# Weighted sums in half blocks, one in each unit, and a rewritten drain of the attention loop

## The chip, the cores and the metric

The program runs on all eight cores of one Trainium2 chip. The sixteen sequences are split two to a core, and the cores exchange nothing. The time of a run is the time of the slowest core in device microseconds. Of the engines, PE is TensorE (matrix products), ACT is ScalarE (functions), DVE is VectorE (reductions and elementwise work), POOL is GpSimd, and SP issues most of the transfers.

## The reference, cut to what matters

```
x = x + 0.5 * ffn(layernorm(x))                 # first
x = x + attention(layernorm(x))                 # att: 16 heads of 8 dimensions, 512 tokens
x = x + 0.5 * ffn(layernorm(x))                 # second

attention: scores = einsum('bhqd,bhkd->bhqk', q, k) * (1 / sqrt(16))
           attn   = softmax(scores)
           out    = einsum('bhqk,bhkd->bhqd', attn, v)   then the output projection
ffn:       w2t(gelu(w1t(x) + b1)) + b2          # weights rounded to -1, 0, 1
```

## The kernel before, in words

A core holds two sequences, A and B, of 512 tokens by 128 numbers. First both go through the first feed-forward part and the projections. Then comes the attention loop, which holds most of the time, and last the output projection and the second feed-forward part. The end of sequence A's work is mixed into the last turns of the loop.

The attention loop works by **groups** of four heads. There are eight groups (four for A, then four for B), and a group has eight **units**, so 64 units in all, numbered from 0. Units 0 to 3 of a group belong to one pair of heads, units 4 to 7 to the other. A unit is 128 queries (for the row maxima) or 128 keys (for the probabilities) of a pair, and s = 0, 1 picks one head of the pair. It goes through these steps:

- `score` (L733): two matmuls, one per head, give 128 queries by 512 keys in one of two double banks `s_pair`. The two use different halves of the array's rows. DVE reduces them to row maxima (`reduce_scores`, L554) and frees the double bank (`s_used`).
- Once the four units of a pair are reduced, POOL splits the maxima (`split_max`), PE turns them (`turn_max`, L749), ACT copies them out (`max_out`, L428) and SP sends them into `q_rows` (`load_max`, L225), where they act as extra rows of the contraction.
- `shifted` (L760), LEAD = 9 units later: for each head one matmul gives 128 keys by 512 queries of score minus maximum, in one bank of a ring. ACT takes the exponential of the bank into `probs` (L420) and frees it (`bank_used`). The ring has three banks, `st_bank`; the turned maxima take a place in it too. A new entry of the ring waits until the entry three places earlier is read.
- `weighted` (L778): for one key block of a group, four matmuls (one for each head, each in its own 32 columns of the array, so they run side by side) multiply V with 512 columns of `probs` and add up in the bank `shared`. These operands are fp32, and the trace has two instructions for each such matmul. Before the change a whole block stands in units 6, 8, 10 and 12, counted from the group's first unit, and none in the units between.
- `o_out` (L435): ACT copies `shared` out after the last block; `turn_o` (L786) transposes it, and `scale` (L561, L563) divides by the row sums on DVE.

Each engine runs its instructions in the order in which the program wrote them. The order on PE is the loop over k at the kernel's end (L843 on): in turn k it issues `turn_max` if one is due, the two `shifted` of unit k - 9, `score` of unit k, and then a `weighted` block or `turn_o` if one is due. On ACT the order is that of the list `ring`, with `o_out` put between two exponentials. For k = 64 to 72 there are no scores left; that stretch is called the drain here. In it A's attention output is turned (L803), projected (L809), normalised on DVE and POOL and turned again (L605), and spare matmuls (`keep_warm`, L647) fill PE.

## Time and profile before

| | |
|---|---|
| time, median of 3 runs | 174.06 us (173.77 to 180.53) |
| the profiled execution | 174.47 us, span 172.7 us on the slowest core, 171.1 to 172.7 over the eight |
| PE busy | 150.6 us, 87% |
| PE weight loads | 77.8 us, 45% |
| DVE busy | 112.8 us, 65% |
| ACT busy | 102.2 us, 59% |
| POOL busy | 44.7 us, 26% |
| chain that ended last | PE 66%, ACT 11%, DVE 9% |

A busy share counts time in which an instruction of the engine is in flight. On PE and ACT neighbouring instructions overlap, so the start-to-start distance says what one costs where an engine works without waiting, and the duration says when its result is there. A row of the timeline merges neighbours of the same kind, with their number behind an x.

### The profile page before, as it was taken

To read this page: it belongs to the slowest core of one execution; us is meant where nothing else is said; L and a number is where in the kernel's file an instruction comes from. 1 tells how busy PE (TensorE), PEld (TensorE's weight loads), DVE (VectorE), ACT (ScalarE), POOL (GpSimd) and SP (SyncE) were. 2 spreads that over 40 slices of the span, in tenths; PEclk is the share of its full clock that TensorE was granted. 3 is DMA by queue.
4 is the path that set the end of the run, shared out by engine and by line. 5 is a ranking of instruction groups with operands and counts; after the bars stand their busy time and mean duration, and the time that the engine had idled before them with its cause. 6 is when DMAs were issued, how large, how long until landed. Compare 5 with 4: busy or idle time off the path is not lost.

```text
span 172.7 us, 2575 instructions; the slowest of 8 cores (171.1 to 172.7 us)
## 1 busy us (share of the span) xinstructions
PE 150.6 (87%) x865; PEld 77.8 (45%) x865; DVE 112.8 (65%) x180; ACT 102.2 (59%) x198; POOL 44.7 (26%) x70
## 2 busy tenths in 40 slices
PE   5268998998999998998998989989989897999792
PEld 5165887653544333333333333332433351358782
DVE  0387474766889987878878878878788242146411
ACT  3112581474657877768768678678687566545150
POOL 8685997761033210000000000000000013000500
PEclk9999999999999999999999999999999999999999
DMA  4910000243022121211210220000000000000011
GB/s 131 221 40 0 0 4 2 55 103 85 2 62 61 38 70 40 63 37 34 61 47 18 64 55 12 0 2 6 0 2 2 0 6 0 2 0 2 4 61 61
DMA packets 4310, 6.26 MB, mean 36 GB/s; under 512 B 1096, under 2 KB 1576, under 8 KB 4296
## 3 DMA queue, kind: packets, MB, share of 16 engines
q1 hardware_dynamic: 4008, 5.56, 12.9%
q10 hardware_dynamic: 288, 0.52, 1.4%
q8 instruction: 7, 0.11, 0.3%
q14 instruction: 7, 0.06, 0.1%
HBM read 1.64 MB, written 0.52 MB: 13 GB/s over the span
## 4 chain that ended last, share of the span: by engine, by line
PE 66%; ACT 11%; DVE 9%; issue 4%; POOL 4%; DMA 4%; ACTq 0%; POOLq 0%
PE shared L778 19%; PE st_bank L760 17%; ACT probs L420 9%; PE s_pair L733 6%; PE s_pair L647 6%; DVE xn L472 4%; DMA res<-in_x 4%; PE st_bank L631 3%; POOL rstd L269 2%; PE s_pair L786 2%; PE st_bank L749 2%; DVE stats L459 2%; PE shared L637 1%; PE st_bank L678 1%; PE shared L641 1%
## 5 line engine op out<-in xcount | busy, mean ns | idle before, releaser
L554 DVE TENSOR_REDUCE row_max<-s_pair 128x2 f32<-128x1024 f32 x64 | 77.3, 1226 | 16.7 <-PE s_pair L733 16.3
L420 ACT ACTIVATE probs<-st_bank 128x512 f32<-128x512 f32 x128 | 67.4, 603 | 20.7 <-PE st_bank L760 20.5
L760 PE MATMUL st_bank<-q_rows,k_rows 64*128 64x512 f32 x128 | 42.0, 469 | 7.1 <-ACT probs L420 7.1
L778 PE MATMUL shared<-probs,v_aug 128*32 128x512 f32 x256 | 34.1, 604 | 1.3 <-issue 1.3
L733 PE MATMUL s_pair<-k_rows,q_rows 64*128 64x512 f32 x128 | 35.0, 436 | 0.0
L760 PEld LDWEIGHTS st_bank<-q_rows,k_rows 64*128 64x128 f32 x128 | 16.7, 183 | 30.0 <-ACT probs L420 23.1
L314 POOL CAST m_stage<-row_max 128x8 fp32r<-128x8 f32 x16 | 3.0, 189 | 84.0 <-DVE row_max L554 84.0
L733 PEld LDWEIGHTS s_pair<-k_rows,q_rows 64*128 64x128 f32 x128 | 14.6, 185 | 5.0 <-issue 5.0
L631 PE MATMUL st_bank<-w_t,h 128*128 128x128 f32 x128 | 15.7, 277 | 0.2
L631 PEld LDWEIGHTS st_bank<-w_t,h 128*128 128x128 f32 x128 | 14.9, 192 | 1.5 <-ACT h L352 1.0
L647 PE MATMUL s_pair<-x_hi,w_t 128*128 128x512 f32 x37 | 15.0, 470 | 0.3 <-DVE row_max L554 0.3
L352 ACT ACTIVATE h<-s_pair,const 128x512 f32<-128x512 f32 x16 | 9.7, 689 | 7.3 <-PE s_pair L619 7.3
L269 POOL TENSOR_TENSOR rstd<-var_eps,minus_half 128x4 f32<-128x4 f32 x6 | 6.2, 1025 | 26.4 <-DVE var_eps L466 26.3
L472 DVE TENSOR_SCALAR xn<-res,mean_var,rstd 128x128 f32<-128x128 f32 x20 | 7.8, 526 | 4.9 <-POOL rstd L269 4.9
L778 PEld LDWEIGHTS shared<-probs,v_aug 128*32 128x32 f32 x256 | 5.1, 107 | 12.0 <-ACT probs L420 7.0
L647 PEld LDWEIGHTS s_pair<-x_hi,w_t 128*128 128x128 f32 x37 | 6.1, 188 | 8.7 <-issue 7.1
L459 DVE BATCH_NORM_STATS2 stats<-res 128x6 f32<-128x128 f32 x24 | 5.2, 280 | 7.3 <-DMA res<-in_x 7.1
L428 ACT ACTIVATE m_turned<-st_bank 16x128 f32<-16x128 f32 x16 | 4.3, 266 | 8.7 <-PE st_bank L749 8.7
L488 DVE SCALAR_TENSOR_TENSOR res<-st_bank,res 128x512 f32<-128x512 f32 x4 | 2.7, 686 | 6.5 <-PE st_bank L631 6.5
L561 DVE RECIPROCAL inv_sum<-s_pair 128x16 f32<-128x16 f32 x7 | 1.8, 257 | 7.9 <-PE s_pair L786 7.9
L653 PE MATMUL shared<-ones 128*128 128x128 f32 x20 | 5.0, 436 | 1.9 <-POOL ident L265 1.9
L614 PE MATMUL s_pair<-x_hi,w_t 128*128 128x512 f32 x16 | 5.6, 479 | 0.8 <-ACT x_hi L347 0.8
(104 smaller groups left out, 140.2 us busy)
## 6 DMA issues: line engine op xcount, KB each, us to landing
q_rows<-q_parts SPq DMA_DIRECT2D x28, 64.0 KB, 2.0
k_rows<-k_parts SPq DMA_DIRECT2D x28, 64.0 KB, 2.0
h<-in_w ACTq DMA_DIRECT2D x2, 256.0 KB, 7.4
res<-in_x SPq DMA_DIRECT2D x2, 256.0 KB, 7.1
out<-res SPq DMA_DIRECT2D x2, 256.0 KB, 2.1
const<-in_consts SPq DMA_DIRECT2D x1, 451.5 KB, 8.9
q_rows<-m_turned SPq DMA_DIRECT2D x16, 8.0 KB
probs<-in_select SPq DMA_DIRECT2D x1, 128.0 KB, 8.7
```

Of the source, the lines that this page charges most:

```text
L269: e.tensor_tensor(rstd[:, b, :], var_eps[:, b, :], minus_half[:, :], ALU.pow).then_inc(norm[b].step, 1)
L352: e.activation(h[:, b, f, :], h_bank(f), ACT.Gelu, bias=b1_c[:, f:f + 1]).then_inc(ffn[b].h_ready, 1)
L420: e.activation(probs[:, v % PROB_SLOTS, kt, s, :], ring_bank(n)[:, :], ACT.Exp, scale=SCALE)\
L459: i = e.bn_stats(stats[:, b, j, :], res[:, b, j, :])
L472: i = e.tensor_scalar(xn[:, b, j, :], res[:, b, j, :], mean_var[:, b, j, 0:1], rstd[:, b, j:j + 1], ALU.subtract, ALU.mult)
L554: e.tensor_reduce(row_max[:, v % 2, :, t], score_bank(n)[:, :, :], AX.X, ALU.max).then_inc(s_used, 1)
L614: e.matmul(h_bank(f), w1_t[:, f * P:(f + 1) * P], x_hi[:, b, :], start=True, stop=False)
L631: i = e.matmul(bank[:, j * D:(j + 1) * D], h[:, b, f, j * P:(j + 1) * P], w2_t[:, f, :], start=(f == 0 and j == 0), stop=(f == FT - 1), sk ...
L647: e.matmul(bank, w1_t[:, 0:P], x_hi[:, B, :], start=True, stop=True)
L733: i = e.matmul(score_bank(n)[:, s, :], q_rows[rows, g, hh, t * P:(t + 1) * P], k_rows[rows, g, hh, :], start=True, stop=True)
L760: e.matmul(ring_bank(n)[:, :], k_rows[rows, g, hh, kt * P:(kt + 1) * P], q_rows[rows, g, hh, :], start=True, stop=True).then_inc(bank_fill ...
L778: i = e.matmul(shared[VW * n:VW * n + VW, :], v_aug[:, b, kt, GROUP * c + n, :], probs[:, slot, kt, s, :], start=(kt == 0), stop=(kt == T ...
```

## The change: what it does

Three things change.

1. `weighted` can do half a block: the same four matmuls over 256 of the 512 queries. In the loop a block becomes two halves in two neighbouring units: block n of a group in units 5+2n and 6+2n. Every unit then has one half. `o_out` moves from unit 13 (after its first exponential) to unit 12 (after its second).
2. In the turns with `turn_max` the second `shifted` stands behind the scores, and the scores are issued in the order s = 1, 0.
3. The drain is written out by hand. From unit 55 on the ring has five banks: the three of `st_bank` and the two halves of `s_pair[1]`. The `shifted` matmuls stand ahead of the whole `weighted` blocks, the last maxima are turned into `s_pair[0]` and copied out by DVE, and the spare matmuls between are gone.

The places in the order of PE. In the loop, before, units 13 and 14 of a group (here u = 53 and 54; `s_pair<-k_rows` are scores, `st_bank<-q_rows` are `shifted`):

```order
L749 MATMUL st_bank0<-ident,m_stage 16x128
L760 MATMUL st_bank1<-q_rows,k_rows 128x512
L760 MATMUL st_bank2<-q_rows,k_rows 128x512
L733 MATMUL s_pair1<-k_rows,q_rows 128x512 x2
L760 MATMUL st_bank0<-q_rows,k_rows 128x512
L760 MATMUL st_bank1<-q_rows,k_rows 128x512
L733 MATMUL s_pair0<-k_rows,q_rows 128x512 x2
L778 MATMUL shared<-probs,v_aug 32x512 x4
L786 MATMUL s_pair1<-ident,o_sb 128x128 x4
```

The same two units now:

```order
L766 MATMUL st_bank0<-ident,m_stage 16x128
L777 MATMUL st_bank1<-q_rows,k_rows 128x512
L746 MATMUL s_pair1<-k_rows,q_rows 128x512 x2
L777 MATMUL st_bank2<-q_rows,k_rows 128x512
L796 MATMUL shared<-probs,v_aug 32x256 x4
L777 MATMUL st_bank0<-q_rows,k_rows 128x512
L777 MATMUL st_bank1<-q_rows,k_rows 128x512
L746 MATMUL s_pair0<-k_rows,q_rows 128x512 x2
L796 MATMUL shared<-probs,v_aug 32x256 x4
L806 MATMUL s_pair1<-ident,o_sb 128x128 x4
```

The weighted block of 512 columns at the end of two units has become one of 256 at the end of each, and the second `shifted` of the first unit went behind the scores.

The end of the drain before, from unit 62 to the turn of the last group's output (L647 are spare matmuls, L605 is A's turn before the second feed-forward part):

```order
L760 MATMUL st_bank2<-q_rows,k_rows 128x512
L760 MATMUL st_bank0<-q_rows,k_rows 128x512
L778 MATMUL shared<-probs,v_aug 32x512 x4
L786 MATMUL s_pair1<-ident,o_sb 128x128 x4
L760 MATMUL st_bank1<-q_rows,k_rows 128x512
L760 MATMUL st_bank2<-q_rows,k_rows 128x512
L778 MATMUL shared<-probs,v_aug 32x512 x4
L647 MATMUL s_pair1<-x_hi,w1_t 128x512
L605 MATMUL s_pair1<-ident,xn 128x128 x4
L778 MATMUL shared<-probs,v_aug 32x512 x4
L647 MATMUL s_pair0<-x_hi,w1_t 128x512 x2
L786 MATMUL st_bank0<-ident,o_sb 128x128 x4
```

The same stretch now:

```order
L777 MATMUL st_bank1<-q_rows,k_rows 128x512
L777 MATMUL s_pair1<-q_rows,k_rows 128x512 x2
L796 MATMUL shared<-probs,v_aug 32x512 x4
L777 MATMUL st_bank2<-q_rows,k_rows 128x512
L777 MATMUL st_bank0<-q_rows,k_rows 128x512
L796 MATMUL shared<-probs,v_aug 32x512 x4
L777 MATMUL st_bank1<-q_rows,k_rows 128x512
L796 MATMUL shared<-probs,v_aug 32x512 x4
L618 MATMUL s_pair0<-ident,xn 128x128 x4
L796 MATMUL shared<-probs,v_aug 32x512 x4
L806 MATMUL st_bank0<-ident,o_sb 128x128 x4
```

Each weighted block now has `shifted` matmuls of later units ahead of it, two of them in `s_pair1`, and the spare matmuls are gone.

The core of the diff:

```diff
-PV_AT, O_OUT, TURN_O = (6, 8, 10, 12), 13, 14
-LAST_PV_AT = (5, 6, 7)
+PV_AT, O_OUT, TURN_O = (5, 7, 9, 11), 12, 14
...
+        drain = place["scores", UNITS - LEAD, 0]
+        drain_banks = [st_bank[(drain + n) % ST_BANKS] for n in range(ST_BANKS)] + [s_pair[1][:, s, :] for s in range(2)]
+
         def ring_bank(n):
-            return st_bank[n % ST_BANKS]
+            return st_bank[n % ST_BANKS] if n < drain else drain_banks[(n - drain) % len(drain_banks)]
...
-                if s == 0 and u >= O_OUT and (u - O_OUT) % UNITS_OF_GROUP == 0:
-                    o_out((u - O_OUT) // UNITS_OF_GROUP)
+                g, rest = divmod(u - O_OUT, UNITS_OF_GROUP)
+                if s == 1 and rest == 0 and 0 <= g < GROUPS - 2:
+                    o_out(g)
+                elif s == 1 and u == UNITS - 6:
+                    o_out(GROUPS - 2)
...
+            e.wait_ge(last_max_turned, 1)
+            e.wait_ge(m_in[LAST_PAIR - 2], M_IN)
+            e.tensor_copy(m_turned[:, LAST_PAIR % 2, :], s_pair[0][0:2 * PARTS * T, 1, 0:P]).then_inc(last_max_out, 1)
...
-                    e.wait_ge(bank_used, n - ST_BANKS + 1)
+                    e.wait_ge(bank_used, n - len(drain_banks) + 1)
...
-            def weighted(g, kt):
+            def weighted(g, kt, half=0, halves=1):
...
+                cols = slice(half * L // halves, (half + 1) * L // halves)
                 for hh in range(PAIRS):
                     slot = (PAIRS * g + hh) % PROB_SLOTS
                     for s in range(2):
                         n = PAIRS * hh + s
-                        i = e.matmul(shared[VW * n:VW * n + VW, :], v_aug[:, b, kt, GROUP * c + n, :],
-                                     probs[:, slot, kt, s, :], start=(kt == 0), stop=(kt == T - 1))
-                i.then_inc(pv_done, 1)
+                        i = e.matmul(shared[VW * n:VW * n + VW, cols], v_aug[:, b, kt, GROUP * c + n, :],
+                                     probs[:, slot, kt, s, cols], start=(kt == 0 and half == 0), stop=(kt == T - 1),
+                                     skip_group_check=True)
+                if half == halves - 1:
+                    i.then_inc(pv_done, 1)
...
-                    shifted(u, 1)
-                if k < UNITS:
-                    score(k)
+                    if not apart:
+                        shifted(u, 1)
+                score(k, (1, 0) if apart else (0, 1))
+                if u >= 0 and apart:
+                    shifted(u, 1)
...
-                    if 0 <= g < GROUPS - 1 and step == at + PV_AT[0]:
-                        weighted(g, n)
+                    if g >= 0 and at + PV_AT[0] in (step, step + 1):
+                        weighted(g, n, at + PV_AT[0] - step, 2)
...
+            shifted_pair(UNITS - 9)
+            shifted(UNITS - 8, 0)
+            weighted(GROUPS - 2, 1)
+            e.wait_ge(s_used, len(taken))
+            e.wait_ge(m_low, LAST_PAIR + 1)
+            e.transpose(s_pair[0][0:2 * PARTS * T, 1, 0:P], m_stage[:, LAST_PAIR % 2, :].bitcast(F32), ident[:, :])\
+                .then_inc(last_max_turned, 1)
+            shifted(UNITS - 8, 1)
+            shifted(UNITS - 7, 0)
+            turn_attn(A, s_pair[0][:, 0, :])
+            shifted(UNITS - 7, 1)
+            shifted(UNITS - 6, 0)
+            weighted(GROUPS - 2, 2)
+            shifted(UNITS - 6, 1)
+            shifted(UNITS - 5, 0)
+            weighted(GROUPS - 2, 3)
+            shifted(UNITS - 5, 1)
+            e.wait_ge(last_max_out, 1)
+            project_out(A, s_pair[0][:, 1, :])
+            shifted_pair(UNITS - 4)
+            turn_o(GROUPS - 2, s_pair[0][:, 0, :])
+            shifted_pair(UNITS - 3)
+            shifted(UNITS - 2, 0)
+            weighted(GROUPS - 1, 0)
...
+            weighted(GROUPS - 1, 2)
+            turn(A, second, s_pair[0][:, 1, :])
+            weighted(GROUPS - 1, 3)
             e.wait_ge(bank_used, len(ring))
             turn_o(GROUPS - 1, st_bank[0])
```

## Rows read from the trace of the kernel before

**Rows 1.** The page: span and the chain that ended last.
```profile
span 172.7 us, 2575 instructions; the slowest of 8 cores (171.1 to 172.7 us)
...
PE 66%; ACT 11%; DVE 9%; issue 4%; POOL 4%; DMA 4%; ACTq 0%; POOLq 0%
```

**Rows 2.** Windows, loop and drain: us, busy PE, PEld, DVE, ACT, POOL, PE clock, DMA.
```profile
58.00:134.00 76.00, 69.62 (x428) 25.99 (x420) 61.96 (x60) 56.12 (x115) 6.10 (x26) 1.00 0.13 31
...
134.00:153.00 19.00, 16.98 (x102) 6.62 (x102) 6.21 (x21) 12.00 (x23) 2.51 (x4) 1.00 0.01 2
```

**Rows 3.** The page, costliest groups: count, busy us, mean ns, idle before.
```profile
L420 ACT ACTIVATE probs<-st_bank 128x512 f32<-128x512 f32 x128 | 67.4, 603 | 20.7 <-PE st_bank L760 20.5
```

**Rows 4.** Timeline (start, us, engine, line, operation) of two units; idle time in brackets.
```profile
101.67 1.17 SPq L214 DMA_DIRECT2D k_rows<-k_parts  x2
...
102.22 0.50 PE L760 MATMUL st_bank<-q_rows,k_rows 64*128 64x512 f32 x2
...
102.55 0.40 PE L733 MATMUL s_pair<-k_rows,q_rows 64*128 64x512 f32 x2
...
102.78 0.39 PE L760 MATMUL st_bank<-q_rows,k_rows 64*128 64x512 f32 x1
102.81 2.06 ACT L420 ACTIVATE probs<-st_bank 128x512 f32<-128x512 f32 x4 [0.83 <-PE st_bank L760]
...
103.05 2.39 DVE L554 TENSOR_REDUCE row_max<-s_pair 128x2 f32<-128x1024 f32 x2 [0.50 <-PE s_pair L733]
...
103.46 0.49 PE L760 MATMUL st_bank<-q_rows,k_rows 64*128 64x512 f32 x1 [0.28 <-ACT probs L420]
...
104.11 1.06 PE L778 MATMUL shared<-probs,v_aug 128*32 128x512 f32 x8
...
105.11 0.28 PE L749 MATMUL st_bank<-ident,m_stage 128*16 128x128 f32 x1
...
105.32 0.50 PE L760 MATMUL st_bank<-q_rows,k_rows 64*128 64x512 f32 x2
```

**Rows 5.** Timeline further on: the copy of a group's output and its turn.
```profile
106.41 0.59 ACT L435 ACTIVATE o_sb<-shared 128x512 f32<-128x512 f32 x1
...
108.25 0.66 PE L786 MATMUL s_pair<-ident,o_sb 128*128 128x128 f32 x4
...
108.84 0.50 PE L760 MATMUL st_bank<-q_rows,k_rows 64*128 64x512 f32 x2
```

**Rows 6.** Timeline: start of unit 5, and the end of the loop.
```profile
55.60 0.28 PE L749 MATMUL st_bank<-ident,m_stage 128*16 128x128 f32 x1
...
134.01 0.73 PE L760 MATMUL st_bank<-q_rows,k_rows 64*128 64x512 f32 x3
```

**Rows 7.** Timeline of the drain: shifted pair and block, A's projection and norm, last blocks.
```profile
138.12 1.16 PE L809 MATMUL s_pair<-const,x_t 128*128 128x128 f32 x8 [0.24 <-DVE x_t L571]
...
139.21 0.50 PE L760 MATMUL st_bank<-q_rows,k_rows 64*128 64x512 f32 x2
139.32 0.69 DVE L577 TENSOR_TENSOR res<-s_pair,res 128x512 f32<-128x512 f32 x1 [1.25 <-PE s_pair L809]
...
139.64 1.07 PE L778 MATMUL shared<-probs,v_aug 128*32 128x512 f32 x8
...
142.67 1.12 DVE L472 TENSOR_SCALAR xn<-res,mean_var,rstd 128x128 f32<-128x128 f32 x4 [1.13 <-POOL rstd L269]
...
145.93 1.06 PE L778 MATMUL shared<-probs,v_aug 128*32 128x512 f32 x8 [1.27 <-issue]
...
151.67 1.06 PE L778 MATMUL shared<-probs,v_aug 128*32 128x512 f32 x8
...
153.55 0.63 PE L786 MATMUL st_bank<-ident,o_sb 128*128 128x128 f32 x4
```

**Rows 8.** Timeline near the end: one run of narrow fp32 matmuls.
```profile
165.61 3.84 PE L631 MATMUL st_bank<-w_t,h 128*128 128x128 f32 x32
```

**Rows 9.** The page, issues of transfers: KB each, us from issue to landing.
```profile
q_rows<-q_parts SPq DMA_DIRECT2D x28, 64.0 KB, 2.0
```

More of the change, by code:

```diff
@@ L167, in build @@
             v, ago = divmod(k - TURN, UNITS_OF_PAIR)
-            if ago == 0 and 0 <= v < GROUPS * PAIRS:
+            if ago == 0 and 0 <= v < LAST_PAIR:
                 ring.append(("max", v))
@@ L586, in _ @@
             normalise(A, second, att[A].done, 1)
-            scale(GROUPS - 2, s_pair[1][:, 1, :])
+            scale(GROUPS - 2, s_pair[0][:, 0, :])
             e.wait_ge(second[A].turned, 1)
-            e.tensor_copy(x_hi[:, A, :], s_pair[1][:, 0, :]).then_inc(second[A].hi, 1)
-            low(A, second, s_pair[1][:, 0, :])
+            e.tensor_copy(x_hi[:, A, :], s_pair[0][:, 1, :]).then_inc(second[A].hi, 1)
+            low(A, second, s_pair[0][:, 1, :])
             scale(GROUPS - 1, st_bank[0][:, :])
@@ L714, in between, with score @@
                     project_v(B, shared)
-            def score(u):
+            def score(u, halves=(0, 1)):
                 v, g, hh, t = pair_of(u)
@@ L730, in score @@
                     keep_warm(RAMP[u], score_bank(n)[:, 0, :])
-                for s in range(2):
+                for s in halves:
                     rows = slice(64 * s, 64 * s + K_ROWS)
@@ L810, in project_out @@
                 i.then_inc(att[b].op_ps, 1)
-            for k in range(UNITS + LEAD):
+            for k in range(UNITS):
                 u = k - LEAD
                 v, ago = divmod(k - TURN, UNITS_OF_PAIR)
-                if ("max", v) in place and ago == 0:
+                apart = ago == 0 and v >= 0
+                if apart:
                     turn_max(v)
@@ L842, in _, with shifted_pair @@
-            turn(A, second, s_pair[1][:, 0, :])
-            weighted(GROUPS - 1, T - 1)
-            keep_warm(TAIL[1], s_pair[0][:, 0, :])
+                    turn_o_between(g)
+            def shifted_pair(u):
+                shifted(u, 0)
+                shifted(u, 1)
+            shifted_pair(UNITS - 9)
+            shifted(UNITS - 8, 0)
+            weighted(GROUPS - 2, 1)
+            e.wait_ge(s_used, len(taken))
+            e.wait_ge(m_low, LAST_PAIR + 1)
+            e.transpose(s_pair[0][0:2 * PARTS * T, 1, 0:P], m_stage[:, LAST_PAIR % 2, :].bitcast(F32), ident[:, :])\
+                .then_inc(last_max_turned, 1)
@@ L845, in _ @@
+            shifted_pair(UNITS - 3)
+            shifted(UNITS - 2, 0)
+            weighted(GROUPS - 1, 0)
+            shifted(UNITS - 2, 1)
+            shifted(UNITS - 1, 0)
+            weighted(GROUPS - 1, 1)
+            shifted(UNITS - 1, 1)
+            weighted(GROUPS - 1, 2)
+            turn(A, second, s_pair[0][:, 1, :])
+            weighted(GROUPS - 1, 3)
             e.wait_ge(bank_used, len(ring))
```

27 lines of the change are left out of this document (11 added, 16 removed).

## The prediction, as put on record before the change was timed

> **What bounds the kernel now.** I read the page first. PE carries 66% of the chain that ended last, far ahead of ACT and DVE [rows 1]. Then the windows: over 76 us of the loop PE is busy 69.6, ACT 56.1 and DVE 62.0 us, at a granted clock of 1.00, which is the 2.4 GHz level [rows 2]. So no engine is quite full. The timeline of two units shows why [rows 4]. PE starts a `shifted` pair at 102.22, the scores at 102.55 and the next `shifted` at 102.78. The one after that stands at 103.46, since it needs a bank that ACT has to read first; it could have stood at 102.78 + 0.23 = 103.01, so PE loses some 0.45 us. Then follows the weighted block, 104.11 to 105.11. Meanwhile ACT ends its four exponentials at 102.81 + 2.06 = 104.87 and gets nothing before the next bank is filled, 105.32 + 0.59. Each engine waits for the other once in two units: ACT behind the 1.0 us block, PE behind ACT, with three banks between them.
>
> The period follows: 102.22 to 105.11 is 2.89 us for two units, and 0.21 more where the maxima are turned (105.11 to 105.32). A group has two of each and one `turn_o` of 0.59 (108.25 to 108.84) [rows 5]: 2 x 2.89 + 2 x 3.10 + 0.59 = 12.6 us. The whole loop agrees: unit 5 begins at 55.60 and the turn of group 5's output ends at 134.01, 78.4 us for a bit over six groups [rows 6].
>
> **The loop after the change.** First PE's own work in a unit, start to start, from [rows 4]: `shifted` pair to scores 0.33 (102.22 to 102.55), from there to the weighted block 0.32 (103.46 to 104.11 is 0.65, a `shifted` with its scores), a whole block 1.00. Of the 1.00 I take 0.10 as fixed, since the first pair of matmuls after a block costs 0.33 and a later one 0.23 (102.55 to 102.78), and the rest by columns. Half a block is then 0.10 + 0.45 = **0.55**. The trace has no block of 256 columns, so the bounds: 0.50 if nothing is fixed, 1.00 if width does not matter. The nearest row for narrow fp32 matmuls is 32 of 128 columns in 3.84 us, 0.12 each [rows 8]; a weighted instruction of 512 columns takes 0.45 for four side by side, so a quarter of the width costs 0.12, close to a quarter of the time. That is why I stand near the lower end. A unit is 0.33 + 0.32 + 0.55 = 1.20, and a group 8 x 1.20 + 2 x 0.21 + 0.59 = 10.6 us. Before, the same sum without the waits is 12.6 - 4 x 0.45 = 10.8. The change hence saves hardly any PE work; what can go is the wait, since fixed costs double and single `shifted` matmuls become pairs.
>
> The Trainium skill, page TensorEngine Tiling (Array Packing), section Instruction Overhead, says that each matmul carries about 60 cycles of overhead whatever its width. By that the two instruction sets of a half block would cost 2 x 0.025 us on top of their columns, an estimate of 0.58 for a half block, and the total would be some 1.4 us above mine. The 0.12 of the narrow row holds 0.013 beyond its columns at 2.4 GHz, half of that.
>
> Next the ring. From the start of a `shifted` to ACT's start is 0.59 (102.22 to 102.81), the exponential takes 0.60 on the mean [rows 3] and a second follows 0.48 behind (2.06 for four is 0.60 and three times 0.487), and PE starts 0.06 after an exponential ends (102.81 + 0.59 = 103.40 to 103.46) [rows 4]. With three banks the second `shifted` of a unit needs the first exponential of the unit before: 0.59 + 0.60 + 0.06 = 1.25 us after that unit's start. So a unit takes **1.25** rather than 1.20. In a unit with the maxima (two a group) the second `shifted` needs the second exponential of the unit before, 1.25 + 0.48 = 1.73 after that unit's start. It stands behind the scores now, at 1.25 + 0.21 + 0.33 = 1.79, and just does not wait: 1.25 + 0.21 = 1.46.
>
> Last `o_out`. It comes after unit 12's second exponential, from 1.55 to 2.15 after that unit's start (0.59 + 2 x 0.48, then 0.59 as in [rows 5]). PE wants to begin the next group's first half block at 1.25 + 0.21 + 0.65 = 2.11, and waits for 2.21: 0.10. ACT's queue behind the copy (`max_out`, then two exponentials) is 0.4 late, which PE meets in unit 14 as some 0.15. The time of `turn_o` lets ACT catch up, and unit 15 costs 1.21. The group: 4 x 1.25 (units 12, 16, 18, 19) + 1.56 (13) + 1.35 (14) + 0.59 + 1.21 + 1.46 (17) = **11.2 us**.
>
> What lies beside it: DVE was busy 62.0 us of 76, or 10.3 us in a group of 12.6, and ACT 56.1, or 9.3 [rows 2]. Their work is the same, so DVE stays 0.9 below PE and ACT 1.9. The maxima reach `q_rows` 2.0 us after issue if they land like the larger transfer [rows 9], and are wanted three units after the turn, 3.9 us, less about 1.1 until the copy is out: 0.8 us to spare. SP issues four row loads behind each, two in 1.17 us [rows 4], so 2.4 us against over 5 us for four units. These cost nothing, but the last two have little left.
>
> Unit 5 starts at 55.60 as before, since the turns before it are governed by scores, reductions and spare matmuls. It takes 1.45 with its new half block; six groups follow, then unit 54 with 1.25 and the turn of 0.59: 55.60 + 1.45 + 67.2 + 1.25 + 0.59 = 126.1 instead of 134.01. **Minus 7.9.**
>
> **The drain.** Before, it runs from 134.01 to 153.55, where the last group's output is turned [rows 6, 7]: 19.5 us, with PE waiting 1.3 us at 145.93 alone and spare matmuls that do nothing. I lay the new order out from its start at 0, with a pair 0.33, a pair and its switch to a weighted block 0.43 (139.21 to 139.64) and a block 1.00 [rows 7]. Unit 55 and half of 56 and the block (6,1) end at 1.65, the maxima and a pair at 2.19, turning A 2.68, a pair and block (6,2) 4.11, a pair and block (6,3) 5.54, one `shifted` 5.87 and the projection 6.96 (1.09, as from 138.12 to 139.21), unit 60 and `turn_o` 7.9. Then unit 61, half of 62, and block (7,0), which waits for unit 60's exponentials until 8.7, ends 9.7; blocks (7,1) and (7,2) end at 11.13 and 12.56. A's norm begins when the projection is done and takes 4.46 until its last row of `xn` (139.32 to 142.67 + 1.12), so 11.5: it is in time. Its turn ends 13.1. From the start of the last block to the turn of the output is 1.88 (151.67 to 153.55), which stays. The turn stands at 15.0 instead of 19.5. **Minus 4.5.** ACT's 18 exponentials at 0.48 need 8.7 and fit in. Three things hide here: the spare matmuls, whose removal leaves PE idle 0.9 us before the last turn, less than the 1.3 us at 145.93, through which the clock stayed at 1.00 [rows 2]; the copy of the last maxima on DVE, with its transfer done 2 us before unit 60; and `scale` for group 6 behind the norm.
>
> What follows the turn, 19.1 us, is the same code. The span becomes 172.7 - 12.4 = 160.3, and with the 1.8 us that lie around it (174.47 against 172.7) 162.1. The profiled execution is 0.4 above the median of the runs, so **161.7 us**, 7% faster.
>
> **The rivals.**
> *The wait stays.* Every unit now puts a pair into a ring of three with the scores queued behind it; before, every second unit waited so. If ACT's answer comes 0.2 us later than the 1.25 of the loop above, each unit loses what was gained, the loop keeps its 12.5 and only the drain gains: 174.1 - 4.5 = 169.6. For it speaks that 1.25 has no slack against 1.20; against it, that ACT and DVE both have over 1 us a group to spare. 0.08.
> *Half a block costs as much as a whole* (the other side). The place is every unit's last step, the price 1.00 instead of 0.55. A group becomes 8 x 1.65 + 1.0 = 14.2, six of them 10.4 more than now, less the drain: 180. It decides from the point where the loop loses what the drain gains, a group of 13.2, which is a half block of about 0.80. For it: the instruction count doubles, and weight loads stay at eight. Against it: the narrow row. 0.05.
> *The clock gives way* once PE has no pauses. The trace shows 1.00 throughout the loop with PE busy 92% [rows 2]. At a lower clock the 10.6 of PE work would stretch; the group reaches 13.2, the break-even, at a clock of 0.84. At that point and below, the kernel is no faster than before. 0.04. The Trainium skill, page TensorE: Matmul & The Clock Gate, section Seeing it yourself, says that three or more cores of a die in dense matmuls bring the die to 13/16 of the clock. By that a group would take some 13.6 and the total about 178. This trace, with eight cores at work, does not show it.
> *The change does not do what it says*: pairs that no longer run side by side in the turns with the maxima, since a score and a `shifted` share the array there. It costs 2 x 0.2 a group, 2.4 us in all, and lies in the range.
>
> **How the numbers follow.** Forecast 0.80, wait stays 0.08, whole-block price 0.05, clock 0.04, something unnamed that stops PE 0.03. The time is the likeliest case, 161.7. Low end: half block 0.50 and no `o_out` waits make a group 10.5, 4.2 less: 157.5. High end: a group of 12.0 (a third of the present waits kept, or the split pairs and 0.58) adds 4.8, and half of the drain's gain lost adds 2.3: 168.8. About 2% is what a measurement of this kernel can tell from no change, so faster means under 170.6. Faster 0.86 (forecast and most of the first rival), same 0.05, slower 0.09.
>
> **What would show it.** Right: units 1.2 to 1.3 us apart, half blocks of 0.5 to 0.6 between the scores and the next `shifted`, PE's idle time behind ACT under 0.1 us a unit, groups of 11.0 to 11.5, DVE over 90% busy in the loop, the clock at 1.00, and 15 us from the last `turn_o` of the loop to the last of all. Wrong: half blocks over 0.7, exponentials with idle time of 0.5 before each pair, `shifted` waiting for the maxima's transfer at each pair's first unit, or a granted clock under 0.9.

## The result, and the profile after

The changed kernel takes **161.09 us** (median of 4 runs, 161.04 to 161.2) against 174.14 us of the kernel before (4 runs). The ratio is 0.926, with a 95% interval of 0.924 to 0.928. The profiled execution took 161.12 us. One execution of the kernel before (180.53 us) and one in each of two experiments (186.02 and 175.88 us) stand apart from the rest and are left out of the ratios; in the last two, for which the cores are on record, the four cores of one die had mean granted clocks of 0.81 to 0.84 and of 0.85 to 0.91. Line numbers below are those of the changed kernel: L777 are `shifted` matmuls, L746 scores, L796 weighted sums, L806 `turn_o`, L766 `turn_max`, L427 exponentials, L564 reductions. In both kernels the lengths of the loop and of the drain are the same on all eight cores within 0.1 us; the cores differ in when they reach the loop.

The page of the changed kernel: span, busy times, the chain that ended last, and the groups of exponentials and `shifted` matmuls:

```profile
span 159.3 us, 2969 instructions; the slowest of 8 cores (158.6 to 159.3 us)
PE 145.8 (92%) x1058; PEld 79.4 (50%) x1058; DVE 112.6 (71%) x181; ACT 102.5 (64%) x197; POOL 44.7 (28%) x70
...
PE 79%; DVE 8%; DMA 3%; ACT 3%; issue 2%; POOL 2%; ACTq 0%
...
L427 ACT ACTIVATE probs<-st_bank 128x512 f32<-128x512 f32 x122 | 66.0, 593 | 15.1 <-PE st_bank L777 13.0
...
L777 PE MATMUL st_bank<-q_rows,k_rows 64*128 64x512 f32 x122 | 34.8, 482 | 0.0
```

Its windows over the loop and the drain (us, busy time of PE, PEld, DVE, ACT and POOL, granted clock, DMA share, GB/s), slowest core:

```profile
58.00:122.00 64.00, 63.66 (x588) 26.80 (x586) 58.49 (x57) 53.86 (x110) 5.94 (x25) 1.00 0.15 36
122.00:139.00 17.00, 16.88 (x123) 6.50 (x120) 8.34 (x24) 14.10 (x27) 2.69 (x4) 1.00 0.01 2
```

Against [rows 1, 2, 3]: PE's share of the chain went from 66% to 79% and ACT's from 11% to 3%. PE is in flight for 63.66 of 64 us of the loop, where it was for 69.62 of 76. The idle time of the `shifted` matmuls is 0.0. ACT still has idle time ahead of its exponentials, 15.1 us for 20.7, but nobody waits for it: PE is full now. The clock is 1.00 in both windows.

The timeline of a group in the loop (start, duration, engine, line, operation, idle time in brackets), from a unit with `turn_max` (a unit of the kind that the prediction calls 17) to the turn of the output and the unit behind it:

```profile
82.52 0.28 PE L766 MATMUL st_bank<-ident,m_stage 128*16 128x128 f32 x1
82.73 0.49 PE L777 MATMUL st_bank<-q_rows,k_rows 64*128 64x512 f32 x1
82.73 0.72 PE L746 MATMUL s_pair<-k_rows,q_rows 64*128 64x512 f32 x2
83.06 0.45 PE L777 MATMUL st_bank<-q_rows,k_rows 64*128 64x512 f32 x1
83.44 0.64 PE L796 MATMUL shared<-probs,v_aug 128*32 128x256 f32 x8
84.01 0.50 PE L777 MATMUL st_bank<-q_rows,k_rows 64*128 64x512 f32 x2
84.35 0.40 PE L746 MATMUL s_pair<-k_rows,q_rows 64*128 64x512 f32 x2
84.67 0.64 PE L796 MATMUL shared<-probs,v_aug 128*32 128x256 f32 x8
85.24 0.51 PE L777 MATMUL st_bank<-q_rows,k_rows 64*128 64x512 f32 x2
...
87.72 0.28 PE L766 MATMUL st_bank<-ident,m_stage 128*16 128x128 f32 x1
...
89.32 0.50 PE L777 MATMUL st_bank<-q_rows,k_rows 64*128 64x512 f32 x2
...
90.56 0.66 PE L806 MATMUL s_pair<-ident,o_sb 128*128 128x128 f32 x4
91.14 0.50 PE L777 MATMUL st_bank<-q_rows,k_rows 64*128 64x512 f32 x2
91.48 0.49 PE L746 MATMUL s_pair<-k_rows,q_rows 64*128 64x512 f32 x2
91.89 0.64 PE L796 MATMUL shared<-probs,v_aug 128*32 128x256 f32 x8
92.46 0.50 PE L777 MATMUL st_bank<-q_rows,k_rows 64*128 64x512 f32 x2
```

A unit runs from 84.01 to 85.24, 1.23 us: 0.34 to the scores, 0.32 to the half block (0.33 and 0.34 in its neighbours), 0.57 for the half block. Unit 17 with its `turn_max` takes 1.49 and the unit four further on, in which the output is copied (the prediction's 13), 1.60 (87.72 to 89.32). The previous turn of an output stands at 79.38, so this group took 11.18 us instead of 12.6.

Where the 13.4 us between the two spans went (172.7 less 159.3):

| stretch | before | after | |
|---|---|---|---|
| up to `turn_max` ahead of unit 1 | 49.91 | 49.05 | -0.9 |
| from there to `turn_max` ahead of unit 5 | 5.69 | 6.04 | +0.35 |
| from there to the drain | 78.4 | 69.8 | -8.6 |
| drain, to the last group's turn of the output | 19.5 | 15.35 | -4.2 |
| the rest | 19.1 | 19.1 | 0 |

The first row is a matter of which core was the slowest, and no part of the change: on core 0 the same instruction stands at 48.36 before and at 48.35 after. The shortest span of the eight cores fell from 171.1 to 158.6 us, by 12.5, which is the sum of the other rows. The second is the change's own doing, and it is a loss:

```profile
49.05 0.28 PE L766 MATMUL st_bank<-ident,m_stage 128*16 128x128 f32 x1
...
50.68 0.62 PE L777 MATMUL st_bank<-q_rows,k_rows 64*128 64x512 f32 x3
51.23 0.73 PE L660 MATMUL s_pair<-x_hi,w_t 128*128 128x512 f32 x2
...
55.09 0.28 PE L766 MATMUL st_bank<-ident,m_stage 128*16 128x128 f32 x1
```

These turns carry spare matmuls (L660) between the first `shifted` and the scores. With the second `shifted` of the unit with the maxima moved behind the scores, it meets the pair of the next unit: the row at 50.68 has three of them in 0.55 us, where the kernel before has a pair in 0.32 (51.55 to 51.87) at that place. That is 0.23; the next pair, 52.22 to 52.67, takes 0.45 instead of 0.33. Together they are the 0.35. On core 0 it is the same: 5.72 us before (48.36 to 54.08), 6.03 after (48.35 to 54.38).

### The profile page after: what moved, and what is told of

Its sections match the earlier page's. It is cut to its first block, busy times and chain, and to the rows that moved or that the text cites. A ratio compares the mean times of both kernels' runs of the same rounds, so it can differ in the third digit from the quotient of the medians.

```text
span 159.3 us, 2969 instructions; the slowest of 8 cores (158.6 to 159.3 us)
## 1 busy us (share of the span) xinstructions
PE 145.8 (92%) x1058; PEld 79.4 (50%) x1058; DVE 112.6 (71%) x181; ACT 102.5 (64%) x197; POOL 44.7 (28%) x70
## 4 chain that ended last, share of the span: by engine, by line
PE 79%; DVE 8%; DMA 3%; ACT 3%; issue 2%; POOL 2%; ACTq 0%
PE shared L796 22%; PE st_bank L777 17%; PE s_pair L746 10%; PE st_bank L644 5%; PE s_pair L660 5%; DMA res<-in_x 3%; DVE xn L482 3%; PE s_pair L806 3%; PE s_pair L627 2%; POOL rstd L276 2%; PE s_pair L632 2%; PE st_bank L766 2%; DVE stats L469 2%; PE shared L618 1%; PE shared L650 1%
## 5 line engine op out<-in xcount | busy, mean ns | idle before, releaser
L564 DVE TENSOR_REDUCE row_max<-s_pair 128x2 f32<-128x1024 f32 x64 | 77.3, 1226 | 10.9 <-PE s_pair L746 10.0
L427 ACT ACTIVATE probs<-st_bank 128x512 f32<-128x512 f32 x122 | 66.0, 593 | 15.1 <-PE st_bank L777 13.0
L796 PE MATMUL shared<-probs,v_aug 128*32 128x256 f32 (+1 forms) x456 | 39.4, 417 | 0.5 <-ACT m_turned L435 0.2
L777 PE MATMUL st_bank<-q_rows,k_rows 64*128 64x512 f32 x122 | 34.8, 482 | 0.0
L746 PE MATMUL s_pair<-k_rows,q_rows 64*128 64x512 f32 x128 | 31.6, 432 | 0.0
L777 PEld LDWEIGHTS st_bank<-q_rows,k_rows 64*128 64x128 f32 x122 | 14.3, 183 | 19.0 <-ACT probs L427 11.8
L796 PEld LDWEIGHTS shared<-probs,v_aug 128*32 128x32 f32 x456 | 9.2, 107 | 18.8 <-ACT probs L427 10.1
L746 PEld LDWEIGHTS s_pair<-k_rows,q_rows 64*128 64x128 f32 x128 | 13.6, 185 | 5.6 <-issue 5.0
L660 PE MATMUL s_pair<-x_hi,w_t 128*128 128x512 f32 x30 | 11.7, 467 | 0.3 <-DVE row_max L564 0.3
L660 PEld LDWEIGHTS s_pair<-x_hi,w_t 128*128 128x128 f32 x30 | 4.9, 188 | 4.1 <-issue 2.9
L627 PE MATMUL s_pair<-x_hi,w_t 128*128 128x512 f32 x16 | 5.6, 480 | 0.8 <-ACT x_hi L354 0.8
L285 POOL MEMSET q_rows<- 128x2048 f32 (+1 forms) x3 | 6.3, 2087 | 0.0
L285 POOL MEMSET k_rows<- 128x3072 f32 (+1 forms) x2 | 6.2, 3088 | 0.0
```

Source lines behind the costliest of these rows:

```text
L285: i = e.memset(rows[:, groups, :, :].bitcast(F32), 0.0)
L427: e.activation(probs[:, v % PROB_SLOTS, kt, s, :], ring_bank(n)[:, :], ACT.Exp, scale=SCALE)\
L564: e.tensor_reduce(row_max[:, v % 2, :, t], score_bank(n)[:, :, :], AX.X, ALU.max).then_inc(s_used, 1)
L627: e.matmul(h_bank(f), w1_t[:, f * P:(f + 1) * P], x_hi[:, b, :], start=True, stop=False)
L660: e.matmul(bank, w1_t[:, 0:P], x_hi[:, B, :], start=True, stop=True)
L746: i = e.matmul(score_bank(n)[:, s, :], q_rows[rows, g, hh, t * P:(t + 1) * P], k_rows[rows, g, hh, :], start=True, stop=True)
```

## Experiments

**The two halves apart.** The first pair of runs tests whether the drain and the loop carry what the table says, and whether they add up. The first kernel has the new drain with the old loop (a diff against the changed kernel):

```diff
-PV_AT, O_OUT, TURN_O = (5, 7, 9, 11), 12, 14
+PV_AT, O_OUT, TURN_O = (6, 8, 10, 12), 13, 14
...
-                if s == 1 and rest == 0 and 0 <= g < GROUPS - 2:
+                if s == 0 and rest == 0 and 0 <= g < GROUPS - 2:
...
-                apart = ago == 0 and v >= 0
-                if apart:
+                apart = False
+                if ago == 0 and v >= 0:
...
-                    if g >= 0 and at + PV_AT[0] in (step, step + 1):
-                        weighted(g, n, at + PV_AT[0] - step, 2)
+                    if g >= 0 and at + PV_AT[0] == step:
+                        weighted(g, n)
```

> The loop as before (whole blocks every second unit, both shifted matmuls ahead of the scores), the drain as changed. Theory (two independent gains): the drain brings what the two traces differ by between the turn of group 5 and the turn of group 7, 19.5 against 15.4 us, so 174.1 - 4.2 = 169.9 us, with the loop at 12.6 us a group. Rival (the drain is short only because the loop hands it over with full banks and a waiting ACT): the drain stays above 17 us and the time above 171.5.

Measured: 169.84 us, ratio 0.978 (0.976 to 0.980), just at the 2% that the prediction wants for "faster" and clear of no change. The second kernel has the new loop with the old drain (against the kernel before; three blocks of the last group but one stay whole, in the drain):

```diff
+                apart = k < UNITS and ago == 0 and v >= 0
...
-                    if 0 <= g < GROUPS - 1 and step == at + PV_AT[0]:
-                        weighted(g, n)
+                    if k < UNITS and g >= 0 and at + PV_AT[0] in (step, step + 1):
+                        weighted(g, n, at + PV_AT[0] - step, 2)
+                if u - UNITS_OF_GROUP * (GROUPS - 2) in (8, 10, 12):
+                    weighted(GROUPS - 2, (u - UNITS_OF_GROUP * (GROUPS - 2) - 6) // 2)
```

> The loop as changed (half blocks, split pair in turns with the maxima), the drain as before with whole blocks at its old places. Theory: 174.1 - 8.7 = 165.4 us, groups of 11.2, a drain of 19.5. Rival (part of the loop's gain is given back in the old drain, which waits for A's norm or the last maxima): a drain of over 21 us, time 167 or more.

Measured: 165.39 us, ratio 0.952 (0.950 to 0.954). The turns of the outputs, first in the kernel with the new drain, then in the one with the new loop:

```profile
81.82 0.66 PE L806 MATMUL s_pair<-ident,o_sb 128*128 128x128 f32 x4
94.41 0.66 PE L806 MATMUL s_pair<-ident,o_sb 128*128 128x128 f32 x4
...
132.81 0.73 PE L777 MATMUL st_bank<-q_rows,k_rows 64*128 64x512 f32 x3
...
148.16 0.63 PE L806 MATMUL st_bank<-ident,o_sb 128*128 128x128 f32 x4 [0.81 <-ACT o_sb L442]
```

```profile
79.51 0.66 PE L792 MATMUL s_pair<-ident,o_sb 128*128 128x128 f32 x4
90.69 0.66 PE L792 MATMUL s_pair<-ident,o_sb 128*128 128x128 f32 x4
```

The old loop keeps its 12.59 us a group and the new drain has its 15.35 (132.81 to 148.16); the new loop has 11.18 by itself and leaves the old drain at 19.5. So neither rival came true. The gains against the runs of before on the same chip are 3.9 and 8.3 us, 12.2 together; the whole change gave 13.05, on another chip. The times go by the slowest core, whose start varies. By the shortest of the eight spans (171.1 us before, 166.9 with the new drain, 162.8 with the new loop, 158.6 with both) the gains are 4.2 and 8.3, and 12.5 for the whole: they add up, and each part works without the other.

**The order in the turns with the maxima.** Here both `shifted` of such a unit stand ahead of the scores again:

```diff
-                apart = ago == 0 and v >= 0
-                if apart:
+                apart = False
+                if ago == 0 and v >= 0:
```

> The changed kernel, but in turns with the maxima both shifted matmuls stand ahead of the scores again. Theory: the second one needs ACT's second exponential of the unit before, 1.73 us after that unit's start, and could begin 0.27 earlier, so PE waits 0.27 with the scores behind it, twice a group, in some twelve turns: 161.1 + 3.3 = 164.4 us. Rival (a pair side by side is cheaper on PE than a split one, and the wait is absorbed elsewhere): 161.1 or less.

Measured: 162.92 us, 0.938 (0.937 to 0.940), 1.8 us more than the changed kernel. It is between the two expectations, at about half of the larger. A unit with the maxima in its timeline:

```profile
82.86 0.28 PE L766 MATMUL st_bank<-ident,m_stage 128*16 128x128 f32 x1
83.07 0.79 PE L777 MATMUL st_bank<-q_rows,k_rows 64*128 64x512 f32 x2
...
84.59 0.50 PE L777 MATMUL st_bank<-q_rows,k_rows 64*128 64x512 f32 x2
```

The unit takes 1.73 us, where the changed kernel has 1.49; the pair of `shifted` lasts 0.79 instead of 0.50, since its second matmul is held back by the ring. In the unit with the output's copy it is 1.71 (88.30 to 90.01) against 1.60. So the group is 0.36 longer (79.71 to 91.25 is 11.54). The delay is real, but it is 0.24 and 0.11, not 0.27 in both. Six groups make 2.2 us, and the 0.35 that the new order costs ahead of unit 5 comes back here (5.71 us from 48.38 to 54.09 on core 0): 1.8, as measured.

A later kernel keeps the new order in one of the two turns only, the one without the copy of the output (and ahead of the loop):

```diff
-                apart = ago == 0 and v >= 0
-                if apart:
+                apart = ago == 0 and v >= 0 and u % UNITS_OF_GROUP != PV_AT[0]
+                if ago == 0 and v >= 0:
```

> The changed kernel with the second shifted matmul behind the scores only in unit 1 of a group, and ahead of them in unit 5 (where the next group's first half block waits for the copy of the last group's output). If the split is worth its 0.3 us only in turns without that copy, as the two traces read: 161.1 within 0.3. Rival (each turn gains the same, 0.15 us): 162.0.

Measured: 161.99 us, 0.933 (0.931 to 0.935), against 161.01 for the changed kernel on the same chip. The rival had the right number and the expectation was wrong: the new order is worth something in that turn as well, though the output's copy delays it anyway. The rival's condition, the same gain in each turn, does not hold: in the trace of this run the group is 11.31 (79.89 to 91.20), 0.13 more than 11.18, where the other turn is worth 0.24. From `turn_max` ahead of unit 1 to the drain it is 76.4 us on every core for 75.8, so 0.6 of the measured 1.0 us belongs to the order; the rest goes with when the slowest core began (49.30 us in this trace, 48.74 in that of the changed kernel beside it).

**Half blocks, but two together.** The halves remain, but they stand back to back in every second unit:

```diff
-PV_AT, O_OUT, TURN_O = (5, 7, 9, 11), 12, 14
+PV_AT, O_OUT, TURN_O = (6, 8, 10, 12), 12, 14
...
-                    if g >= 0 and at + PV_AT[0] in (step, step + 1):
-                        weighted(g, n, at + PV_AT[0] - step, 2)
+                    if g >= 0 and at + PV_AT[0] == step:
+                        weighted(g, n, 0, 2)
+                        weighted(g, n, 1, 2)
```

> The changed kernel with half blocks, but both halves of a block in the same unit (6, 8, 10, 12), one behind the other. Theory (the gain comes from spreading PE's long piece over two units, not from narrower matmuls): PE and ACT wait for each other again as before, and the two halves cost 0.14 more than a whole: groups of 12.6 to 13.2, time 161.1 + 6 x 1.7 = 171.3 us, range 169 to 174. Rival (narrow matmuls themselves, or their order, give the gain): under 164 us.

Measured: 170.04 us, 0.979 (0.977 to 0.981), the time of the kernel that has only the new drain. It is inside the expected range. Its timeline:

```profile
100.34 0.50 PE L777 MATMUL st_bank<-q_rows,k_rows 64*128 64x512 f32 x1 [0.26 <-ACT probs L427]
...
101.00 1.07 PE L796 MATMUL shared<-probs,v_aug 128*32 128x256 f32 x16
102.00 0.50 PE L777 MATMUL st_bank<-q_rows,k_rows 64*128 64x512 f32 x2
```

PE's wait behind ACT is back, 0.26 to 0.28 us in every second unit, and the group is 12.6 again (82.78 to 95.40). So the larger part of the loop's gain, 12.59 to 11.54 with the old order in the turns with the maxima, comes from the even spacing of the halves, not from their size; the new order adds the 0.36. The second finding is in the row of 16 instructions: two halves in a row take 1.00 us, just what one whole block takes [rows 4]. Splitting costs nothing by the instruction; the 0.14 that was expected for it is not there.

**Which engine sets 1.23 us?** The prediction had two candidates close together: PE's own work (1.20) and the ring of three banks (1.25). One kernel shortens PE's work only, by cutting six of the eight half blocks of a group to 128 columns. It leaves out the sums of the other queries, and its exponentials have a thousandth of their scale; this and the next two kernels ran twice each:

```diff
+                if halves == 2 and kt > 0:
+                    cols = slice(cols.start, cols.start + 128)
```

> The changed kernel with half blocks over 128 instead of 256 columns for key blocks 1 to 3 of a group in the loop (the sums of the other queries are left out, and the exponential's scale is a thousandth of its own, so that no sum is zero). Theory (PE's own work sets the unit's 1.23 us): six of eight units get 0.11 shorter, 38 of them, 161.1 - 4.2 = 157 us, units of 1.12. Rival one (the ring of three banks and ACT's answer set it, 1.25 by the sum on record): units stay at 1.23, the time above 160. Rival two (DVE, 1.19 to 1.23 us for a reduction): units stay at 1.2 and over, with DVE busy all the time.

Measured: 157.32 us, 0.906 (0.903 to 0.908), as expected. The stretches that the cut does not touch keep their length (6.05 us ahead of unit 5, 15.36 in the drain), so the other scale is not what shortens it. The starts of two units that are two apart, on PE, and ACT beside them:

```profile
92.95 0.58 PE L777 MATMUL st_bank<-q_rows,k_rows 64*128 64x512 f32 x2
...
95.21 0.59 PE L777 MATMUL st_bank<-q_rows,k_rows 64*128 64x512 f32 x2
```

```profile
92.39 4.50 ACT L427 ACTIVATE probs<-st_bank 128x512 f32<-128x512 f32 x8
```

With the same ring and the same exponentials, a unit takes 1.10 to 1.16 us. So the ring does not hold a unit at 1.25, nor at 1.23: in the changed kernel PE's own work is the bound. It is not far off, though. The narrow block takes 0.35 (93.70 to 94.05), so PE alone would need about 1.0 (0.34 + 0.33 + 0.35); instead the pair of `shifted` stretches to 0.58 to 0.64, because its second matmul starts later than its first, and ACT runs eight exponentials without a pause. The narrow block is 0.22 shorter than a half, twice the 0.11 that was expected, and the ring takes half of that back, so the agreement in the time is partly luck. The ring's limit is thus near 1.1.

The next kernel shortens DVE's work only: the reduction reads half of the scores and leaves out the other keys (with the same small scale).

```diff
-                e.tensor_reduce(row_max[:, v % 2, :, t], score_bank(n)[:, :, :], AX.X, ALU.max).then_inc(s_used, 1)
+                e.tensor_reduce(row_max[:, v % 2, :, t], score_bank(n)[:, :, 0:L // 2], AX.X, ALU.max).then_inc(s_used, 1)
```

> The changed kernel with row maxima over the first 256 of 512 keys (the other keys are left out of the maxima, and the exponential's scale is a thousandth of its own), which shortens a reduction on DVE by about 0.27 us. Theory (PE bound): 161 us within 0.5. Rival (DVE bound): 3 us or more faster.

Measured: 160.23 us, 0.9225 (0.919 to 0.926), 0.9 less than the changed kernel. That is outside both expectations, and a reduction became 0.54 us shorter (0.69 for 1.23), not 0.27. DVE is not the bound, but it takes part once in a group. The turned output takes one of the two double banks, so the scores behind it need the other one, which the reduction of the unit just before still reads. In this kernel that reduction, the `shifted`, the weights of the scores and what follows:

```profile
89.72 0.69 DVE L564 TENSOR_REDUCE row_max<-s_pair 128x2 f32<-128x512 f32 x1 [0.71 <-PE s_pair L746]
...
90.76 0.49 PE L777 MATMUL st_bank<-q_rows,k_rows 64*128 64x512 f32 x2
90.87 0.19 PEld L746 LDWEIGHTS s_pair<-k_rows,q_rows 64*128 64x128 f32 x2
...
91.10 0.40 PE L746 MATMUL s_pair<-k_rows,q_rows 64*128 64x512 f32 x2
91.42 0.64 PE L796 MATMUL shared<-probs,v_aug 128*32 128x256 f32 x8
91.99 0.50 PE L777 MATMUL st_bank<-q_rows,k_rows 64*128 64x512 f32 x2
```

In the changed kernel (its matmuls of the same place are the last four rows of its timeline above):

```profile
90.10 1.23 DVE L564 TENSOR_REDUCE row_max<-s_pair 128x2 f32<-128x1024 f32 x1 [0.18 <-PE s_pair L746]
...
91.44 0.22 PEld L746 LDWEIGHTS s_pair<-k_rows,q_rows 64*128 64x128 f32 x2
```

There the reduction ends at 91.33 and the weights of the scores follow at 91.44, 0.30 behind the `shifted`; here they follow 0.11 behind them. From the scores to the half block it is 0.41 in the changed kernel and 0.32 here. That unit is 1.32 instead of 1.23, and the group 11.09 instead of 11.18. Six groups make 0.5 of the 0.9 us. The rest lies ahead of unit 1: from the first `turn_max` to the second it is 4.36 to 4.39 us on the eight cores for 4.73 to 4.74, and at that place PE waits 0.32 us for a reduction in the changed kernel.

A kernel with both cuts:

> Both narrowings together. If PE bounds the unit and DVE is not close: the same 157 us as with the narrow sums alone. If DVE becomes the next bound once PE is shorter: clearly faster than the narrow sums alone. If the ring binds at 1.23 to 1.25 us a unit: no faster than 160 us, with PE idle in each unit and ACT's exponential as what ends it.

Measured: 156.33 us, 0.900 (0.896 to 0.905), 1 us below the one with the narrow block alone. Its units alternate between 1.19 and 1.07 (starts at 91.83, 93.02, 94.09 and 95.28), 2.26 for two as with the narrow block alone (92.95 to 95.21), though a reduction now takes 0.69 instead of 1.23. Neither DVE nor PE's own work holds it there, so the ring is what remains. The gain of this kernel over the other is that of the shorter reductions again: 0.36 ahead of unit 1 and 0.09 in each group (10.45 for 10.54).

**The spare matmuls ahead of the loop.** The turns k = 7 to 13, of which those from k = 9 on have `shifted` matmuls, carry two spare matmuls each (RAMP, L660), put there to keep PE busy. From k = 10 on PE's sequence is the longer one: a turn with two spare ones takes 1.33 (52.67 to 54.00), and DVE, at 1.23 a reduction, is idle 0.3 to 0.5 us before some. A reading of this kind offers itself as an improvement:

```diff
-WARM_UP, RAMP, TAIL = (6, 4), (4, 1, 1, 1, 1, 1, 1, 2, 2, 2, 2, 2, 2, 2), 4
+WARM_UP, RAMP, TAIL = (6, 4), (4, 1, 1, 1, 1, 1, 1, 1, 1, 1, 1, 1, 1, 1), 4
```

> The changed kernel with one spare matmul instead of two in each of turns 7 to 13. If PE is the bound there too (a turn is 0.33 + 0.67 for two spares + 0.33 = 1.33 us, two turns with maxima more), a turn gets 0.22 shorter until DVE's 1.2 us binds: DVE's idle time between 50 and 56 us, some 1.1 us, goes: 161.1 - 1.0 = 160.1 us. Rival (DVE, or what feeds it, already sets these turns): 161.1 within 0.3.

Measured: 160.54 us, 0.922 (0.921 to 0.924), between the two expectations; the changed kernel beside it on the same chip follows below. With none in those turns (the last seven numbers are 0):

> The same with none. If DVE binds once one spare is gone: as with one, 160.0 within 0.4. If the clock falls because PE waits more: granted clock below 1.00 between 45 and 60 us and a time of 161 or more.

Measured: 161.96 us, 0.931 (0.929 to 0.933). Leaving all of them out costs 1.4 us more than leaving out one in two. The windows of core 1 in that run show why: PE's clock fell.

```profile
46.00:48.00 2.00, 0.82 (x6) 0.40 (x4) 2.00 (x2) 1.29 (x2) 0.00 (x0) 1.00 0.15 36
...
50.00:52.00 2.00, 2.00 (x10) 1.12 (x8) 1.75 (x3) 1.97 (x4) 0.00 (x0) 0.50 0.16 39
...
60.00:62.00 2.00, 2.00 (x21) 0.95 (x17) 2.00 (x2) 1.82 (x4) 0.79 (x1) 1.00 0.17 40
```

After 2 us in which PE was in flight for 0.82, the granted clock goes to 0.50, the level of 1.2 GHz, and is 1.00 again from 60 us on. The half block in between shows the price:

```profile
55.51 1.08 PE L796 MATMUL shared<-probs,v_aug 128*32 128x256 f32 x8
56.52 0.79 PE L777 MATMUL st_bank<-q_rows,k_rows 64*128 64x512 f32 x2
```

It takes 1.01 us, where it takes 0.57 at 2.4 GHz. In the window from 44 to 56 us six of the eight cores had a mean clock of 0.64 to 0.70; cores 5 and 6 kept 1.00 and have the shortest spans, 156.7 and 157.5 us, against 159.0 to 160.4 for the others. Without the fall the idea is right, since 156.7 is 1.9 us under the shortest span of the changed kernel, 158.6; with it, it is worth nothing. The spare matmuls are not waste.

The changed kernel and the kernel with one spare matmul were then timed side by side on one chip:

> The changed kernel itself once more, beside the two others of this call. All theories: 161.1 us within 0.3.

> The kernel with one spare matmul in turns 7 to 13 again, on the same chip as the changed one. If its gain is real: 0.4 to 0.9 us below the changed kernel, the unit that first has a weighted half some 0.5 us earlier. Rival (the 0.6 us were between chips): within 0.2 us of it.

Measured: 161.01 us (ratio 0.927, 0.925 to 0.929) and 160.13 us (0.9215, 0.920 to 0.923). The second beats both kernels, by 0.9 us against the changed one; the stretch between `turn_max` ahead of unit 1 and of unit 5 is 5.35 in it (48.52 to 53.87) instead of 6.04, and the one from the first `turn_max` to the second 4.27 instead of 4.74; 0.17 comes back between units 5 and 9 (5.30 for 5.13). Its granted clock stays at 1.00 on all eight cores from 44 to 56 us, with PE in flight for 11.4 of 12 us (11.7 with two spare ones).

## Why the prediction came out as it did

The forecast was 161.7 us and its main mechanism holds: PE's wait behind the ring is gone, and the drain is shorter because `shifted` matmuls run ahead of the blocks. Its last link does not: PE's own work sets the unit, not the ring. Several terms were off too, and some of the agreement is errors that offset each other.

- **The loop, minus 7.9 forecast, minus 8.6 measured.** The step that failed is the count of the groups: "six groups follow", each of 11.2 with its `turn_o` of 0.59, and then unit 54 "and the turn of 0.59". From unit 6 to unit 54 only five outputs are turned, those of units 14, 22, 30, 38 and 46. One turn of 0.59 stands too much. The six groups took 66.5 us (56.53 to 123.03) where 67.2 was summed, and unit 5 (1.44 for 1.45) and unit 54 (1.24 for 1.25) are as said.
- **Half a block, 0.55 forecast, 0.57 measured.** The argument by the narrow row [rows 8] led to the right end of a range from 0.50 to 1.00. The half of 256 columns takes 0.57 and the one of 128 takes 0.35, so 128 columns cost 0.22, and 0.13 is left beside the columns for the 0.10 that was said to be fixed. Two halves back to back cost 1.00, which is four times 0.22 and the 0.13 once: it is paid once for a row of such matmuls, and not for each set of four. That the change between kinds of matmul is what costs it was not tested. The Trainium skill, page TensorEngine Tiling (Array Packing), section Instruction Overhead, gives about 60 cycles for every matmul, and the estimate by it was 0.58. The size agrees with the 0.57, but the 1.00 us for two halves in a row does not show such an overhead where four matmuls run side by side.
- **"So a unit takes 1.25 rather than 1.20."** The number is near (1.23) and its cause was wrong. The ring was said to hold every unit; the kernel with narrow sums has units of 1.10 to 1.16 on the same ring. The step assumed that both matmuls of a pair start together. They work on different rows, so the second may start later than the first: the narrow kernel's pairs last 0.58 to 0.64 for 0.50, and 1.25 less that lag of 0.08 to 0.14 is 1.11 to 1.17. What makes 1.23 is PE's own 0.33 + 0.33 + 0.57. It was low at 1.20 by the half block's 0.02 and 0.01 in the other terms.
- **The group, 11.2 forecast, 11.18 measured, term by term:** the four plain units 4.94 for 5.00; unit 13 with the output's copy 1.60 for 1.56; unit 14 1.24 for 1.35; `turn_o` 0.59; unit 15 1.32 for 1.21; unit 17 1.49 for 1.46. The delay on ACT was put into unit 14 and did not occur there; the delay in unit 15 was not foreseen. It is DVE's, whose work was said to lie beside PE's with 0.9 us to spare: true for the group, not for the one place at which a turned output holds one of the two double banks and the scores need the bank of the reduction just before.
- **The drain, minus 4.5 forecast, minus 4.2 measured.** The change from a pair of `shifted` to a matmul that uses the whole array was put at 0.33, as within the loop. It takes 0.42 to 0.43, each of the three times (126.72 to 127.15, 130.58 to 131.00, 132.09 to 132.52). The turn of A's attention output takes 0.59 and not 0.49. Together that is 0.35 to 0.4, the whole difference between 15.0 and 15.35. The rest stands where it was laid out, as the timeline of the changed kernel shows:

```profile
124.86 0.73 PE L777 MATMUL st_bank<-q_rows,k_rows 64*128 64x512 f32 x3
...
126.72 0.50 PE L777 MATMUL s_pair<-q_rows,k_rows 64*128 64x512 f32 x2
127.15 0.66 PE L823 MATMUL s_pair<-ident,attn 128*128 128x128 f32 x4
...
140.21 0.63 PE L806 MATMUL st_bank<-ident,o_sb 128*128 128x128 f32 x4 [0.81 <-ACT o_sb L442]
```

- **"Unit 5 starts at 55.60 as before", the second step that failed.** The turns ahead of it were said to be governed by scores, reductions and spare matmuls. They hold one of the new orders too, and it costs 0.35 there. That it was not seen in the sum is because the slowest core of after began 0.9 us earlier than that of before.
- **The sum.** In us of span: 0.9 less by the core's start, 0.35 more ahead of unit 5, 0.7 less in the loop, 0.35 more in the drain. That is 159.4 for the 160.3 forecast, and 159.3 was measured. The profiled execution of before was 0.4 above its median, that of after 0.03 above, so the median is only 0.6 lower than said. Without the core's start the three errors cancel (0.35 less 0.7 plus 0.35), and that is luck: the shortest span fell by 12.5 us where 12.4 was forecast.
- **The rivals.** The wait does not stay (idle time of `shifted` 0.0). Half a block does not cost a whole one. The clock does not give way in the loop: 1.00 with PE in flight 63.66 of 64 us. The Trainium skill, page TensorE: Matmul & The Clock Gate, section Seeing it yourself, says that three cores of a die in dense matmuls bring the die to 13/16 of the clock; with all eight cores at work, no trace here shows that level in the loop. The means of 0.81 to 0.91 named with the result could be it; those executions have no trace, so this stays open. Losses of clock that the traces do show came after a stretch with little PE work and went to the level of 1.2 GHz: that in the kernel without spare matmuls, and one ahead of the loop. On core 0 of the changed kernel the granted clock is 0.50 from 10 to 14 us, after 0.05 us of PE work between 8 and 10, and `turn_max` ahead of unit 1 stands at 48.35 there as on cores that kept 1.00.

What stays open is why the cores reach the loop at different times (`turn_max` ahead of unit 1 at 48.33 to 49.05 us in the changed kernel), on which the time of the slowest core hangs. Not tried was the old order in the turns ahead of unit 5 together with one spare matmul. The 0.35 that the new order costs there with two spare ones bounds what it could give, as an estimate; with one, the reductions pause for only 0.16 and 0.30 us there and may leave less.

## What to carry to other kernels

When two engines each wait for the other once in a period and neither is full, look at how evenly the work of each is spread before looking for less work: here the same columns in two portions, spread evenly, gave 1.05 us of a 12.6 us period, and the same two portions back to back gave nothing. A bound worked out from a chain of latencies should be tested by shortening the other candidate, since here the chain came to 1.25 us beside a period of 1.23 and still did not set it. And once the wait is gone, look again at filler work that was sized for the old pace, but take it out in steps and read the granted clock each time.

## What the hardware showed beyond that

- Four fp32 matmuls side by side over 256 columns, twice in a row, take 1.00 us, the same as four over 512. Standing alone between other matmuls they take 0.57, and over 128 columns 0.35: 0.22 for 128 columns and 0.13 once.
- In the drain, matmuls on the whole array or four on its columns follow a `shifted` pair, or a single one, after 0.42 to 0.43 us, start to start (131.00 behind 130.58, 132.52 behind 132.09). In the loop the scores, which use the array's rows in the same way, follow the pair after 0.33 to 0.34. By these rows an estimate for the change of kind is 0.1 us; no run takes it apart.
- The clock can fall where PE looks busy on the whole. From 44 to 56 us PE was in flight for 10.5 of 12 us on core 1 in the kernel without spare matmuls, with one stretch of 0.82 in 2 us, and windows after it are at the 1.2 GHz level, back at 1.00 from 60 us on. The 10.5 is high in part because matmuls last longer at that level: cores 5 and 6, at 1.00, were in flight for 10.2. Core 5 of the same run had the same 0.82 in 2 us earlier, from 44 to 46 us, and kept 1.00; these rows do not tell why one fell and the other did not.
